# A two-layer decoder on one core: first loads and first output product of the second layer placed in the last half of self attention

### Which function is being tuned?

```python
# layer 0: recurrent mixer, cross attention and a feed-forward part; its result x is (2, 1024, 256)
qkv = x @ W_qkv                                  # layer 1: 16 heads of 64
a   = softmax(q @ k.T / 8) @ v                   # self attention over 1024 tokens
x   = layernorm(x + a @ W_out)                   # W_out is (1024, 256)
x   = layernorm(x + cross_attention(x, ctx, mask))
out = layernorm(x + fp4_feed_forward(x))
```

### What was edited?

The buffers and semaphores of `w_o`, attention rows, old x and the first product move to a class `Head` that is made ahead of self attention. In the last pair the sync engine issues the loads of `w_o`, old x and the attention rows of batch entry 0; the rows of entry 1 are loaded after the last store of a first half has landed. TensorE does the group-0 product of entry 0 in two parts inside the last half, and that of entry 1 behind the last denominators, all into the rough scores' banks; ScalarE copies both out at the end of its self-attention program. The second layer begins with the feed-forward weights and then the turning of the normalised x. Its `xT` buffers are now slices of the one that self attention has used.

```diff
+class Head:                      # wo, aT, x1, y1 and their semaphores
+    def load_w / load_a / load_x # the DMAs of the second layer, unchanged
+    def pe(self, pe, g, b, j, to):
+        if j == 0:
+            pe.wait_ge(self.w_loaded, 16)
+            pe.wait_ge(self.a_loaded[b], 16 * g + 16)
+        for c in range(self.CT):
+            mm = pe.matmul(to, self.aT[b][:, c, j * P:(j + 1) * P], self.wo[:, c, :], start=(c == 0), stop=(c == self.CT - 1))
+        if j == CTILES - 1:
+            mm.then_inc(self.y1_made[b], 1)
+    def act(self, act, g, b, bank):
+        act.wait_ge(self.y1_made[b], g + 1)
+        act.activation(self.y1[b][:, :, :].rearrange("p j c -> p (j c)"), bank, ACT.Copy).then_inc(self.y1_ready[b], 1)
...
 # self attention, sync engine
                     load_v(*of)
+                if last:
+                    head.load_w(sp)
+                    for c in range(B):
+                        head.load_x(sp, 0, c)
                 if not first:
                     store(h if b == 1 else h - 1, n - 1, 1 - b, 1)
+                if last:
+                    sp.wait_ge(stored[0], 16 * (N - 1))
+                    head.load_a(sp, 0, 0)
...
                 moves(PAIRS - 1, N - B + b, b, False, b == B - 1)
+            sp.wait_ge(stored[0], 16 * N)
+            head.load_a(sp, 0, 1)
             store(PAIRS - 1, N - 1, B - 1, 1)
...
 # self attention, tensor engine
                     attend(hp, b, 0)
+                    if not more:
+                        pe.wait_ge(rough_taken, 2 * N * NROUGH)
+                        head.pe(pe, 0, 0, 0, rough[:, 0, 0:D])
                     rough_next(5)
...
                     scores(hp, b, hf, 6)
+                    if not more:
+                        head.pe(pe, 0, 0, 1, rough[:, 0, D:2 * D])
                     rough_next(7)
...
             mm.then_inc(made, 1)                 # last denominators
+            for j in range(CTILES):
+                head.pe(pe, 0, 1, j, rough[:, 1, j * D:(j + 1) * D])
...
 # self attention, scalar engine
             take_den(Fills(N - 1, False, True).end() + 1, 2 * N - 1)
+            for b in range(B):
+                head.act(act, 0, b, rough[:, b, :])
...
 # second layer
-            sp.dma_start(wo[:, :, :], w_o.rearrange("(k p) c -> p k c", p=P)).then_inc(w_loaded, 16)
-            for c in chains:
-                load_a(0, c)
-            for c in chains:
-                load_x(0, c)
...
             fp4.setup_pe(pe)
-            pe.wait_ge(w_loaded, 16)
-            for c in chains:
-                for j in range(CTILES):
-                    c.attended_pe(pe, 0, j)
             for c in chains:
                 c.flip1.pe(pe, 0)
...
             fp4.setup_act(act)
-            for c in chains:
-                c.attended_act(act, 0)
```

More of the change, by code:

```diff
@@ L1685, in _, with __init__, load_w, load_a @@
             ends(beside, Beside((T - LEAD, layer.pe(pe, NI - 1))))
-def self_attention(nc, ident, ones, xT, w, w_qkv, kq_rows, v_rows, aT_rows):
+class Head:
+    CT = AH * AD // P
+    def __init__(self, room, w_o, x_rows, aT_rows):
+        self.w_o, self.x_rows, self.aT_rows = w_o, x_rows, aT_rows
+        sbs, sems = (lambda n, s: [room.sb(f"{n}{b}", s) for b in range(B)]), (lambda n: [room.sem(f"{n}{b}") for b in range(B)])
+        self.wo, self.w_loaded = room.sb("wo", [P, self.CT, D]), room.sem("w_loaded")
+        self.aT, self.x1, self.y1 = sbs("aT", [P, self.CT, GT]), sbs("x1", [P, CTILES, D]), sbs("y1", [P, CTILES, D])
+        self.a_loaded, self.in_loaded, self.y1_made, self.y1_ready = sems("a_loaded"), sems("in_loaded"), sems("y1_made"), sems("y1_ready")
+    def load_w(self, sp):
+        sp.dma_start(self.wo[:, :, :], self.w_o.rearrange("(k p) c -> p k c", p=P)).then_inc(self.w_loaded, 16)
+    def load_a(self, sp, g, b):
+        sp.dma_start(self.aT[b][:, :, :], self.aT_rows[:, b, bass.ts(g, GT)].rearrange("(c p) t -> p c t", p=P)).then_inc(self.a_loaded[b], 16)
+    def load_x(self, sp, g, b):
+        sp.dma_start(self.x1[b][:, :, :], self.x_rows[b, bass.ts(g, GT), :].rearrange("(j p) c -> p j c", p=P)).then_inc(self.in_loaded[b], 16)
+    def pe(self, pe, g, b, j, to):
[9 more added lines that the diff above has]
+        act.activation(self.y1[b][:, :, :].rearrange("p j c -> p (j c)"), bank, ACT.Copy).then_inc(self.y1_ready[b], 1)
+def self_attention(nc, ident, ones, xT, w, w_qkv, kq_rows, v_rows, aT_rows, head):
     NQ = T // P
@@ L2331, in down_pe, with second_layer @@
             mm.then_inc(self.y_ready, 1)
-def second_layer(nc, ident, later, x_rows, aT_rows, w_o, out):
-    CT = AH * AD // P
+def second_layer(nc, ident, later, head, xT, out):
     with ExitStack() as ctx:
@@ L2340, in second_layer @@
         banks = [room.ps(f"bank{i}", [P, 512]) for i in range(8)]
-        half, wo, w_loaded = room.sb("half", [P, CTILES]), room.sb("wo", [P, CT, D]), room.sem("w_loaded")
+        half = room.sb("half", [P, CTILES])
         context, fp4 = later.context, later.fp4
@@ L2349, in __init__ @@
                 self.ch = ch = Chain(room, b, banks[4 * b:4 * b + 4])
[L2350 to L2353, removed]
+                self.x1, self.x, self.xT = head.x1[b], ch.sb("x", [P, CTILES, D]), xT[:, :, b, :]
+                self.y1, self.in_loaded, self.y1_made, self.y1_ready = head.y1[b], head.in_loaded[b], head.y1_made[b], head.y1_ready[b]
+                self.stored = ch.sem("stored")
                 self.norm1 = Norm(ch, "norm1", self.x1, self.x1, lambda j: self.y1[:, j, :], self.y1_ready, half)
@@ L2361, in attended_pe @@
             def attended_pe(self, pe, g, j):
[L2363 to L2368, removed]
+                head.pe(pe, g, self.ch.b, j, self.ch.y(j, 1))
             def attended_act(self, act, g):
-                act.wait_ge(self.y1_made, g + 1)
-                act.activation(self.y1[:, :, :].rearrange("p j c -> p (j c)"), self.ch.banks[1][:, :], ACT.Copy).then_inc(self.y1_ready, 1)
+                head.act(act, g, self.ch.b, self.ch.banks[1][:, :])
             def queries_pe(self, pe, g):
@@ L2409, in _ @@
                         sp.wait_ge(c.y1_made, g + 1)
-                        load_a(g + 1, c)
+                        head.load_a(sp, g + 1, c.ch.b)
                     for c in chains:
                         sp.wait_ge(c.norm2.ready, g + 1)
-                        load_x(g + 1, c)
+                        head.load_x(sp, g + 1, c.ch.b)
                 for c in chains:
@@ L2590, in program @@
                     [a["w_gate"], a["w_up"], a["w_down"]])
-        keep_ctx = ExitStack()
-        keep = Room(nc, keep_ctx, "keep")
+        keep = Room(nc, ctx, "keep")
         xT_last, w_pair = keep.sb("xT", [P, KT, B, T - EARLY]), keep.sb("w_pair", [P, KT, 3 * P])
@@ L2615, in program @@
         mixer_ctx.close()
-        self_attention(nc, ident, ones, xT_last, w_pair, a["w_qkv"], kq_rows, v_rows, aT_rows)
-        keep_ctx.close()
-        second_layer(nc, ident, later, x_rows, aT_rows, a["w_o"], outs[0])
+        head = Head(Room(nc, ctx, "head"), a["w_o"], x_rows, aT_rows)
+        self_attention(nc, ident, ones, xT_last, w_pair, a["w_qkv"], kq_rows, v_rows, aT_rows, head)
+        second_layer(nc, ident, later, head, xT_last, outs[0])
 def layout(v):
```

### Where does the old version spend its time?

One profiled execution on the slowest core, in us unless ns is written; L12 is line 12 of the kernel. 1 busy time (PEld: TensorE's weight loads), 2 busy tenths in 40 slices (PEclk: granted clock), 3 DMA queues, 4 the chain that ended last, 5 costly groups with the idle time before them and its releaser, 6 DMA issues. The chain is left out here.

```text
span 2784.5 us, 42524 instructions
## 1 busy us (share of the span) xinstructions
PE 2063.7 (74%) x11308; PEld 1210.6 (43%) x11308; DVE 2220.6 (80%) x10063; ACT 1731.5 (62%) x5762; POOL 654.1 (23%) x343
## 2 busy tenths in 40 slices
PE   6233555766666757667576769999999998799997
PEld 3122334454545544555445433333333332565654
DVE  5999999999999999999999846666666665186668
ACT  3578888888888888888888224444444444222231
POOL 0000000000000000000000027887787788000000
PEclk9655556576676676656757669999999999799998
DMA  4833222343343432333333011111111110201100
GB/s 110 166 100 66 51 56 67 70 115 81 81 104 82 116 83 71 102 81 100 88 70 87 5 38 31 56 45 40 45 34 51 34 49 12 88 12 43 46 8 8
DMA packets 154021, 180.27 MB, mean 65 GB/s; under 512 B 20916, under 2 KB 128344, under 8 KB 153816
## 3 DMA queue, kind: packets, MB, share of 16 engines
q1 hardware_dynamic: 153816, 178.00, 25.5%
HBM read 138.08 MB, written 39.88 MB: 64 GB/s over the span
## 5 line engine op out<-in xcount | busy, mean ns | idle before, releaser
L1595 ACT ACTIVATE mix_cand<-mix_pre,mixer_cbuf 128x32 f32<-128x32 f32 x2048 | 592.9, 289 | 151.0 <-DVE mix_pre L1521 75.6
L1592 ACT ACTIVATE mix_cand<-mix_state,mixer_cbuf 128x32 f32<-128x32 f32 x2048 | 653.8, 319 | 28.2 <-DVE mix_state L1513 4.7
L1508 DVE SCALAR_TENSOR_TENSOR mix_prod<-mixer_keys,mixer_cbuf,mix_cand 128x65 f32<-128x65 f32 x2048 | 580.0, 283 | 55.9 <-ACT mix_cand L1595 48.6
L1521 DVE SCALAR_TENSOR_TENSOR mix_pre<-mixer_keys,mix_gap,mix_state 128x32 f32<-128x32 f32 x2048 | 523.5, 256 | 27.7
L1513 DVE SCALAR_TENSOR_TENSOR mix_state<-mix_cand,mixer_cbuf 128x32 f32<-128x32 f32 x2048 | 504.2, 246 | 0.1
L2048 POOL TENSOR_TENSOR self_psum<-self_psum,self_prob 128x1024 f32<-128x1024 f32 x192 | 452.5, 2357 | 138.2 <-ACT self_prob L1970 130.2
L2062 DVE TENSOR_REDUCE self_tops<-self_rough 128x2 f32<-128x1024 f32 x252 | 307.5, 1220 | 202.7 <-PE self_rough L1844 196.6
L1626 PE MATMUL mix_out<-all_ident,mix_state 128*128 128x128 f32 x504 | 150.8, 397 | 415.3 <-ACT mix_flat L1575 372.0
L1970 ACT ACTIVATE self_prob<-self_sco 128x1024 f32<-128x1024 f32 x256 | 261.4, 1025 | 314.9 <-PE self_sco L1857 279.3
L876 POOL TENSOR_TENSOR mix_st_norm_rstd<-mix_st_norm_var,mix_half 128x2 f32<-128x2 f32 x24 | 17.4, 725 | 1323.4 <-DVE mix_st_norm_var L869 1323.4
L1626 PEld LDWEIGHTS mix_out<-all_ident,mix_state 128*128 128x128 f32 x504 | 78.3, 196 | 497.8 <-ACT mix_flat L1575 421.2
(11 more groups left out here) (395 smaller groups left out, 3466.9 us busy)
## 6 DMA issues: line engine op xcount, KB each, us to landing
mixer_keys<-k_rows SPq DMA_DIRECT2D x256, 260.0 KB, 5.1
mix_early_w<-in_w_qkv SPq DMA_DIRECT2D x48, 384.0 KB, 4.0
kq_rows<-mix_early_row SPq DMA_DIRECT2D x96, 128.0 KB, 2.1
self_qk<-kq_rows SPq DMA_DIRECT2D x16, 768.0 KB, 4.8
aT_rows<-self_aT SPq DMA_DIRECT2D x32, 256.0 KB, 2.7
two_aT<-aT_rows SPq DMA_DIRECT2D x8, 1024.0 KB, 6.8
v_rows<-mix_early_row SPq DMA_DIRECT2D x48, 128.0 KB, 1.8
self_v<-v_rows SPq DMA_DIRECT2D x16, 384.0 KB, 3.5
```

The lines of the kernel that those rows point to most:

```text
L1508: dve.scalar_tensor_tensor(prod[:, b, :], keys[:, h, b, s_, :], coef(NIB, h, s_, b), cand[:, b, s % 2, :], ALU.mult, ALU.mult, accum_out=g ...
L1521: dve.scalar_tensor_tensor(pre[b], keys[:, h, b, s_, NS:2 * NS], gap[:, b:b + 1], state[:, hp, sp_, b, :], ALU.mult, ALU.add).then_inc(pre ...
L1592: act.activation(cand[:, b, (s + 1) % 2, NS:2 * NS], state[:, hp, sp_, b, :], ACT.Copy, scale=cbuf[:, h, KEEP, b, s_:s_ + 1]).then_inc(kep ...
L1595: act.activation(cand[:, b, (s + 1) % 2, 0:NS], pre[b], ACT.Tanh, scale=cbuf[:, h, BETA, b, s_:s_ + 1]).then_inc(c_ready[b], 1)
```

### What were the times without the change?

| | |
|---|---|
| time, median of 3 runs | 2783.05 us (2777.99 to 2784.57) |
| profiled execution's own time | 2786.26 us |
| its span | 2784.5 us |
| mean granted TensorE clock | 0.781 |
| PE busy | 2063.7 us (74%) |
| DVE busy | 2220.6 us (80%) |
| ACT busy | 1731.5 us (62%) |
| POOL busy | 654.1 us (23%) |
| last half of self attention and what follows it, to the stage's end | about 2336.5 to 2370.5 us |
| second layer | 2370.5 us to the end |

### What was predicted before the run?

A chain of waits, not an engine's load, was taken to bound the kernel where the change acts. 22 us sooner less a 7.5 us later stage start gave some 14 us off: 2769 us, range 2762 to 2777.

### Faster or slower?

Faster: a run takes 0.77% less time than it did.

| | before | after |
|---|---|---|
| time, median | 2782.95 us (2777.99 to 2784.57, 4 runs) | 2760.64 us (2759.84 to 2761.47, 4 runs) |
| profiled execution's span | 2784.5 us | 2759.8 us |
| ratio | | 0.9923, 95% interval 0.9904 to 0.9942 |
| mean granted TensorE clock | 0.781 | 0.779 |

The kernel became 22.3 us faster. The page of the changed kernel has the same amounts of work: on TensorE, VectorE and ScalarE 2060.4, 2220.3 and 1730.4 us.

What follows compares the result with a forecast made beforehand.

Steps and rivals of the forecast that it cites:

- main step: Second layer's start: only weights beside two memsets and two normalisations remain; second turn about 8 us after it, 22 us sooner.
- later start of the second layer: End of self attention: late rows at 2369 to 2370, then 7.9 us of matmuls and a copy; stage starts 7.5 us later.
- last step: Behind the second turn: everything should shift as a whole, since both chains' queries wait for that turn.
- The cost inside the last half: Self attention's last half: first chain's product, some 7.9 us ahead of scores of tiles 5 and 7, delays denominators 6 us.
- The way to slower: Inserted matmuls at half clock add 7.9 us inside the last half and behind it, late load 3; roughly 2788 us; slower 0.04.

### Why was the prediction too small, though its main step held?

The forecast was 2769 us, 14 us off, with 2762 to 2777 us as its range. Measured were 2760.6 us, 22.3 us off, in the first comparison, and 2764.9 us, 17.0 us off, in a second one. The direction and the main step were right. Two steps failed. The later start of the second layer was put at 7.5 us, with the second chain's late rows, product and copy as what ends last; it was 5.7 us, and the closing reciprocal, multiplication and store end last. And the last step had everything behind the second turn shift as a whole, so that no other part of the program enters the sum: the first two profiles differed by 8.2 us more in parts that the change leaves alone. With the measured sizes the sum is 16.5 us, which from 2783 us gives about 2766.5 us, inside the range. What took the first comparison out of it is the other 5.8 us, and their cause is shown only in part.

**The main cause of the measured gain** is that the product of the attention rows with `w_o` no longer stands in the second layer's serial start, where VectorE waits for it. From that start to the turn of the second chain's x it was 29.84 us and is 7.60 us. With only the loads moved it was 25.2 us, with one chain's product moved as well 18.9 us, and only with both moved 7.6 us; on one chip the kernel took 2775.5 us with one chain's product moved and 2764.9 us with both. The stage's start lost more than the product's 15.7 us: the wait of 3.5 us for its rows and the turning of the weights (6.3 us) stand ahead of VectorE no more either, while the first chain's normalisation, which used to run beside the product, now counts in full (3.4 us).

**The start of the second layer.** The forecast said that the second turn would come 22 us sooner after it, as only two memsets and two normalisations on VectorE would remain on the path, 8 us. Measured: 22.2 us and 7.6 us. Right.

**The cost inside the last half.** The forecast said that the inserted matmuls put the last denominators 6 us later, since GpSimd's sum already waits for the exponential of tile 5. Measured: 5.6 us, and that wait grew from 0.79 to 4.59 us. Right. The forecast didn't ask what another place would cost: with both products behind the denominators, these came 5.6 us sooner again, but TensorE's product ended last, and the stage began 0.9 us later. The two placements took 2764.9 and 2765.0 us.

**The stage's later start.** The forecast said 7.5 us: rows of the second chain at 2369 to 2370 us, then 7.9 us of matmuls and a copy, with the closing reciprocal, multiplication and store ending about 1 us earlier beside them. Measured: 5.7 us, and the closing chain sets it. From the start of the denominators to the stage's start it took 9.4 us before the change and 9.5 us after it. With the second chain's product taken away from behind the denominators the stage still started 40.22 us after a fixed multiplication in the last half, against 40.23 us with it. The product's copy is over 0.5 us before the stage's start, so the two are close. So this term is just the denominators' own 5.6 us. The product path lost its place as the last to end because two sizes in it were too large. The late rows came at or within 0.3 us of the end of the denominators, 2364.5 us in the new trace, which ran 3.4 us ahead by then, so about 2368 us on the old one's scale; the loads' median from issue to landing had been 6.8 us in the profile before and is 5.7 us now. And the 32 matmuls took 7.15 us, not 7.9 us, which was half of a stretch whose first half ran at a mean granted clock of 0.80.

The Trainium skill, in "TensorE: Matmul & The Clock Gate" (Part 1, the HAM clock gate), has TensorE at half rate when it has been idle and at full rate when it has been busy. By that rule the product is slower behind a wait, and the traces agree: 15.74 us behind 3.47 us of waiting, 14.08 us with the rows there.

**The rest of the program.** The terms above give 16.5 us. The first two profiles lie 24.7 us apart: 3.4 us more in the mixer layer, ahead of all that is changed, and 4.8 us more behind the second turn. In the last part the difference goes with the granted clock: the same changed kernel had 379.3 us there in one profile and 383.2 us in another, with the last down product and norm at clock 1.00 in 4.8 us or at 0.76 in 6.5 us; and a kernel with nothing moved, only the buffers placed anew, had 379.5 us there at a median of 2781.3 us. The same page and part of the Trainium skill calls the number of slow matmuls run-variable, since the gate's phase is not tied to the kernel. Two profiles of one kernel do differ in their clock here; what set it is not shown. The mixer layer ended between 1626.2 and 1634.4 us in eight profiles of kernels that leave it alone, at 1626.2 and 1632.8 us for one and the same kernel (both products behind the denominators). What sets it is open, and the mean clock isn't it: the changed kernel's shorter layer had 1000.8 us of TensorE's busy time at 0.65, the one before 996.3 us at 0.66. The first four runs of the changed kernel (2759.8 to 2761.5 us) and the later five (2763.9 to 2767.4 us) don't overlap, while the kernel before had 2783.0 and 2781.9 us beside them. Why they sit 4 us apart is open. The first comparison's own interval, 16.1 to 26.7 us, still holds the 16.5 us of the terms, so it gives no ground for a larger effect of the change.

**The way to slower** that was named, half clock in the last half and a late load, didn't come: each 16 inserted matmuls took 3.72 us, the 32 behind the denominators 7.15 us at a mean granted clock of 1.00, and the late rows cost TensorE 0.24 us of waiting at most.

### What carries over to other kernels?

At a stage's border look for the serial piece that one engine makes while the next one waits, and put it where the first engine still works for the stage before: it is worth all that it held up there, less what the border moves, here 22.2 us less 5.7 us. Ask which of the things that end the earlier stage ends last: 7.15 us of matmuls beside that chain cost nothing here. Price the parts by marks inside the traces, which repeated to 0.1 us here, since the medians of one kernel lay 4 us apart in two comparisons; a range for a 16 us change has to include that too. Moving only the loads takes away the wait for them, here 3.5 us and 1.7 us of slow matmuls behind it, and leaves the work that follows.

### What did the hardware show that was not expected?

- The matmuls behind a wait of 3.5 us on TensorE were slower: 64 matmuls took 15.74 us behind it (mean granted clock 0.80 in the first 8.7 us) and 14.08 us without (1.00).
- Turning over the weights, TensorE's first work in the second layer, was affected too: the first 24 matmuls took 4.78 us in the kernel before, where TensorE had been idle 8.29 us ahead of them (mean granted clock 0.70 in the first 6.3 us), and 3.14 us in the changed kernel, where it had been idle 1.07 us (1.00). There that isn't on the path.
- Two profiles of one kernel differed by 4.1 us over three stretches of the last 90 us or so, where the granted clock differs and the work doesn't.
